# Attention and two expert layers on eight cores: the first loads in another order, with two waits between them

## The chip, the cores and the metric

The kernel runs on all 8 cores of one Trainium2 chip as one program. Each core works on its own share and exchanges nothing with the others; the cores share the memory that the inputs come from. The time of a run is device microseconds of the slowest core. The time before is the median of 3 runs, 407.55 us (406.04 to 407.83). One further run was profiled; it took 406.84 us, and the span from its first to its last instruction on the slowest core (core 1) is 404.9 us.

An engine has its own instruction queue and works through it in order: PE (matrix products; PEld is its weight load), DVE (vector), ACT (scalar functions), POOL (general vector work), SP (which here only issues transfers). Engines meet at semaphores: an instruction waits until a count is reached, and what stands behind it on its engine waits too.

## The reference

```
x = x + attention(layernorm(x))        # W_qkv and W_proj divided by their spectral estimates sigma
x = x + moe(layernorm(x))              # 8 experts, top 2, and a shared expert of twice the width
x = x + gate(layernorm(x))             # x * softplus(W1 x) * (W2 x . W3 x)
x = x + moe(layernorm(x))              # the same weights again
```

x is 2 x 2048 x 256 in float32. Attention is causal with 16 heads of 16. For each of the two weights, `sigma = v W u2` with `v = W u / |W u|` and `u2 = W^T v / |W^T v|`, where u is an input vector.

## The kernel before, in words

Four cores share one of the two sequences. Core r of the four owns every fourth row (512 queries), and computes keys and values of all 2048 rows itself. The 2048 rows come in four chunks of 512 (chunk 0 to chunk 3), each a tile `xs` of 128 partitions by 4 by 256; there are three such tiles, and chunk 3 takes the tile of chunk 0. The core's own rows are the tile `x` and stand first in the order: `SEQ = ("q", 0, 1, 2, 3)`, so that load n = 0 is the own rows and loads n = 1 to 4 are chunks 0 to 3. Each chunk is 512 KB.

Products are taken in float32 split into a high and a low part (three matmuls for one product, lines 943 to 945). So a weight block passes ACT (high part, `projection_high`, line 777) and POOL (low part, `projection_low`, line 643) before PE may use it. The weight W_qkv comes in three blocks of 256 columns: query columns (block 0), key columns (block 1) and value columns (block 2), each 256 KB.

For each n the chain through the engines is this. DVE takes statistics of the rows (lines 1302 to 1311) as soon as the load has landed; POOL makes 1/std and the shift from them (`inverse_std`, lines 620 and 624); ACT normalises in place (line 760); PE transposes into PSUM (line 963); ACT copies the high part (`split_high`, line 739) and DVE takes the low part (`split_low`, line 1325) to `xt`; PE projects to keys or queries in two halves m (`project`, line 976); ACT and DVE split the result to `kst` (lines 801 and 1330); SP stores it or copies it on (lines 515, 521, 503).

The order on each engine is written out by hand, and the change touches what waits in it:

- DVE: statistics of n = 0 and 1, `split_low(0)`, statistics of n = 2 (chunk 1), then for n = 0 on: `keys_low(n, 0)`, `split_low(n + 1)`, `keys_low(n, 1)`, statistics of n + 3. So while statistics of chunk 1 wait for their load, `split_low(1)` stands behind them, and PE waits for that with the projection of chunk 0.
- ACT: high part of block 0, normalise n = 0, `split_high(0)`, high part of block 1, normalise n = 1, high part of block 2 (the value columns), and only then the loop with the query halves of `kst`, `split_high(1)` and normalise n = 2.
- POOL: `inverse_std(2)`, low part of the value columns, three small operations on the value tile, `inverse_std(3)`, then the product of W_qkv and u (`prod`, line 665), which waits for all six loads of the u vectors and W_proj (`s_u` at 6 * 16), then `inverse_std(4)` and the second product (line 668).
- SP: the first loads (lines 480 to 492), then chunk 3, which waits until chunk 0 has been transposed (line 494), then the stores: both halves of the queries go to memory (line 515), SP waits until the first store has landed, and loads the queries back in another layout with six transfers (`load_queries(0)`, line 503); then chunk 0's keys are copied into the key tile `kp` with six transfers (`first_group`, line 521), which PE needs for its first score product for the running maxima (line 1062).

ACT's queue also issues transfers: the key mask rows go into two partitions of `kp` from a row in memory, 16 rows of 8 KB (line 784), once that row has landed.

The loads of the change are these lines of SP's queue:

```
load_x(0); load_w(0); load_x(1); load_w(1); load_w(2); load_x(2); load_x(3)
ub <- u_qkv (to 128 partitions), ub <- u_proj (to 128 partitions)
wait s_wpz;  wp_raw <- W_proj, four transfers
wait s_tr;   load_x(4)
```

Of the kernel before, what the change touches and what calls it, by code (L numbers as in the profile page):

```python
# [221 lines left out]
def build(nc, xk_in, xq_in, krow_in, live_in, wqkv_in, uqkv_in, sqkv_in, wproj_in, uproj_in, sproj_in,  # L222
# [11 lines left out]
    with ctx:  # L234
# [3 lines left out]
        def sem(name):  # L238
            return ctx.enter_context(nc.semaphore(name))
# [166 lines left out]
        s_x = [sem(f"s_x{n}") for n in range(NSEQ)]  # L406
# [58 lines left out]
        def _(sp):  # L465
            xk_v = xk_in.rearrange("(c t p) d -> c p t d", t=TPC, p=P)

            def load_x(n):
                if SEQ[n] == "q":
                    sp.dma_start(x[:, :, :], xq_in.rearrange("(t p) d -> p t d", p=P)).then_inc(s_x[n], 16)  # L470
                else:
                    sp.dma_start(xs[xs_of[n]][:, :, :], xk_v[SEQ[n]]).then_inc(s_x[n], 16)
# [3 lines left out]
            def load_w(n):  # L476
                cols = slice(n * D, (n + 1) * D)
                sp.dma_start(wq[:, :, cols], wq_v[:, :, cols]).then_inc(s_w[n], 16)
# [2 lines left out]
            load_w(0)  # L481
            load_x(1)
            load_w(1)
            load_w(2)
            load_x(2)
            load_x(3)
            sp.dma_start(ub[:, 0:3 * D], uqkv_in[None, :].to_broadcast([P, 3 * D])).then_inc(s_u, 16)
            sp.dma_start(ub[:, 3 * D:4 * D], uproj_in[None, :].to_broadcast([P, D])).then_inc(s_u, 16)
            wp_v = wproj_in.rearrange("(g h d) n -> h d g n", h=HPG, d=HD)
# [239 lines left out]
        def _(act):  # L729
# [114 lines left out]
            for k in range(NSTEP):  # L844
                g, j, _, end = STEPS[k]
                w0, _ = step_cols(k)
                if k >= PRING:
                    act.wait_ge(s_pv, k - PRING + 1)
                if joined(k):
                    act.wait_ge(s_s2, 2 * k + 2)  # L850
                    both = ps2[j % 2][:, :, :].rearrange("p r (s c) -> p (r s) c", c=MINW)
                    act.activation(pr[k % PRING][:, :, w0:end], both[:, :, w0 - end + MINW:MINW],  # L852
                                   ACT.Exp, scale=exp_scale[:, 0:1]).then_inc(s_ex2, 2)
                else:
                    for r in range(2):
                        act.wait_ge(s_s2, 2 * k + r + 1)
                        act.activation(pr[k % PRING][:, 2 * r:2 * r + 2, w0:CH], ps2[r][:, :, w0:CH],  # L857
                                       ACT.Exp, scale=exp_scale[:, 0:1]).then_inc(s_ex2, 1)
                for i in SLOTS[k]:
                    if STREAM[i][1] == "turn":  # L860
                        transposed_max(i)
                if k in PREP:
                    piece_high(PREP[k])
                g, at = g - 1, k - g * KT
                if g >= 0 and at == (F_HIGH if g < NG - 2 else F_HIGH_NEXT):
                    act.wait_ge(s_am, g + 1)
                    act.activation(ah[g][:, :], rdb[:, :], ACT.Copy).then_inc(s_ah, 1)
                if k == HALF_HIGH_AT:
                    last_high(0)
                if k == LN0_HIGH:  # L870
                    split_high(NSEQ)
# [68 lines left out]
        def _(pe):  # L940
# [124 lines left out]
            def scores(k, r):  # L1065
                g, j, _, end = STEPS[k]
                _, c0 = step_cols(k)
                if j == 0 and r == 0:
                    pe.wait_ge(s_m[g], 16)

                if joined(k):
                    if r == 0:
                        pe.wait_ge(s_ex2, 2 * (k - 1) + (not joined(k - 1)))
                elif j > 0:
                    pe.wait_ge(s_ex2, 2 * (k - 1) + r + 1)
                elif k > 0:
                    pe.wait_ge(s_ex2, 2 * (k - 1 + r))
                keys_ = kp[0:ROWS, HPG // 2 * g + r, j * P:(j + 1) * P]
                if joined(k):

                    to = ps2[j % 2][:, r, :].rearrange("p (s c) -> p s c", c=MINW)[:, :, c0 - end + MINW:MINW]
                    mm = pe.matmul(to, keys_, qp[g % RING][0:ROWS, r:HPG:2, c0:end], start=True, stop=True)  # L1082
                else:
                    for s in range(2):
                        mm = pe.matmul(ps2[r][:, s, c0:CH], keys_, qp[g % RING][0:ROWS, query_place(2 * r + s), c0:CH],  # L1085
                                       start=True, stop=True)
                if not joined(k):
                    mm.then_inc(s_s2, 1)
                elif r == 1:
                    mm.then_inc(s_s2, 2)  # L1090
# [648 lines left out]
```

## Time and profile before

| | us |
|---|---|
| median of 3 runs | 407.55 (406.04 to 407.83) |
| profiled execution | 406.84 |
| its span, slowest core | 404.9 |
| spans of the 8 cores | 402.4 to 404.9 |
| PE busy, share of the span | 376.7 (93%) |
| DVE, ACT, POOL busy | 264.6, 223.4, 151.8 |

The difference of the profiled execution and its span, 1.9 us, lies around the instructions. In the page's chain of work that ended last, each step is followed back to what released it; 75% of the span are on PE in it. The busy share of PE over forty equal slices is low only at the start, where the first loads have not landed:

```profile
PE   0679889999999999999999999999999999999996
DMA  6866848269612002030073000000000000000000
```

One digit is a slice of 10.1 us, in tenths.

### The profile page before, as it was taken

The numbers are of one execution on the slowest core, as the hardware profiler recorded it, in microseconds if no ns is written. First come the engines' busy times: TensorE is split into PE (matmuls) and PEld (weight loads), VectorE is DVE, ScalarE is ACT, GpSimd is POOL, SyncE is SP. The second block draws the span as 40 slices with busy tenths as digits, with TensorE's granted clock in tenths as the row PEclk, the third lists the DMA queues.
The fourth block names the chain that finished last, engine by engine and source line by source line (L and its number), as shares of the span: only waits on it lengthen the run. The fifth ranks groups of instructions, "written<-read, shape, count | busy, mean of one in ns | idle before, by whom it ended". The sixth has DMA issues, their size and how long they took to land.

```text
span 404.9 us, 7499 instructions; the slowest of 8 cores (402.4 to 404.9 us)
## 1 busy us (share of the span) xinstructions
PE 376.7 (93%) x2786; PEld 304.0 (75%) x2786; DVE 264.6 (65%) x654; ACT 223.4 (55%) x390; POOL 151.8 (37%) x216
## 2 busy tenths in 40 slices
PE   0679889999999999999999999999999999999996
PEld 0458778675555564555488999999999999999995
DVE  2377756788888988926337876576945688464433
ACT  1658534257777777768857753546354464443330
POOL 6465034044523543552157590131431414322331
PEclk9989989759999999999999999999999999999999
DMA  6866848269612002030073000000000000000000
GB/s 167 196 199 182 253 124 170 50 182 231 130 40 80 1 3 81 1 123 36 0 185 145 1 2 2 0 2 2 1 2 2 0 2 2 0 16 13 0 2 26
DMA packets 14167, 26.87 MB, mean 66 GB/s; under 512 B 3275, under 2 KB 7716, under 8 KB 13732
## 3 DMA queue, kind: packets, MB, share of 16 engines
q1 hardware_dynamic: 13522, 26.22, 24.2%
q8 instruction: 22, 0.36, 0.4%
q10 hardware_dynamic: 610, 0.18, 0.3%
q14 instruction: 13, 0.11, 0.1%
HBM read 18.99 MB, written 5.78 MB: 61 GB/s over the span
## 4 chain that ended last, share of the span: by engine, by line
PE 75%; DVE 13%; ACT 6%; issue 3%; DMA 2%; POOL 1%; DVEq 0%; ACTq 0%; POOLq 0%
PE bank L1062 9%; PE ps L943 9%; PE ps L944 8%; PE ps L945 8%; PE bank L1105 6%; PE bank L943 6%; PE ps L1082 5%; PE bank L945 5%; PE bank L944 5%; PE ps L1085 4%; DVE part L1403 3%; PE bank L1108 2%; PE ps L963 2%; DMA x<-xq_in 2%; DVE hf L1636 1%
## 5 line engine op out<-in xcount | busy, mean ns | idle before, releaser
L943 PE MATMUL ps<-xtf,whi 128*128 128x256 f32 x320 | 91.2, 285 | 1.4 <-DVE hf L1636 1.4
L944 PE MATMUL ps<-xtf,whi 128*128 128x256 f32 x320 | 90.5, 283 | 0.0
L945 PE MATMUL ps<-xtf,w_lo 128*128 128x256 f32 x320 | 90.5, 283 | 0.0
L726 POOL TENSOR_TENSOR hh<-hf,hh 128x512 fp32r<-128x512 f32 x30 | 39.4, 1314 | 107.7 <-ACT hh L919 107.7
L1062 PE MATMUL bank<-kp,qp 97*128 97x512 f32 x144 | 60.3, 455 | 3.2 <-DVE part L1403 1.8
L943 PEld LDWEIGHTS ps<-xtf,whi 128*128 128x128 f32 x320 | 61.3, 192 | 2.2 <-POOL w_lo L629 1.0
L944 PEld LDWEIGHTS ps<-xtf,whi 128*128 128x128 f32 x320 | 61.4, 192 | 0.0
L945 PEld LDWEIGHTS ps<-xtf,w_lo 128*128 128x128 f32 x320 | 61.4, 192 | 0.0
L919 ACT ACTIVATE hh<-hf 128x512 fp32r<-128x512 f32 x40 | 25.3, 632 | 63.2 <-DVE hf L1636 63.1
L1403 DVE TENSOR_REDUCE part<-bank 128x1 f32<-128x512 f32 x84 | 53.8, 685 | 8.8 <-PE bank L1062 8.6
L1636 DVE SCALAR_TENSOR_TENSOR hf<-ps,b,sil 128x256 f32<-128x256 f32 x80 | 35.0, 478 | 37.0 <-PE ps L945 23.9
L857 ACT ACTIVATE pr<-ps,exp_scale 128x1024 f32<-128x1024 f32 (+7 forms) x48 | 42.1, 925 | 17.0 <-PE ps L1085 16.8
L1558 DVE SCALAR_TENSOR_TENSOR x<-bank,gate,x 128x256 f32<-128x256 f32 x80 | 34.9, 478 | 20.8 <-PE bank L945 20.8
L629 POOL TENSOR_TENSOR w_lo<-w_raw,whi 128x256 fp32r<-128x256 f32 x60 | 45.5, 780 | 5.7 <-ACT whi L747 5.6
L909 ACT ACTIVATE sil<-ps,b 128x256 f32<-128x256 f32 x80 | 33.3, 468 | 24.1 <-PE ps L945 23.8
L943 PE MATMUL bank<-whi,hh 128*128 128x256 f32 x160 | 46.6, 292 | 0.0
L852 ACT ACTIVATE pr<-ps,exp_scale 128x1024 f32<-128x1024 f32 (+7 forms) x48 | 38.0, 802 | 14.9 <-PE ps L1082 14.1
L1062 PEld LDWEIGHTS bank<-kp,qp 97*128 97x128 f32 x144 | 28.2, 204 | 23.3 <-DVE part L1403 13.0
L944 PE MATMUL bank<-w_lo,hh 128*128 128x256 f32 x160 | 45.3, 283 | 0.0
L945 PE MATMUL bank<-whi,hh 128*128 128x256 f32 x160 | 45.2, 283 | 0.0
L693 POOL TENSOR_SCALAR_AFFINE_SELECT pr<-pr 128x128 f32<-128x128 f32 x64 | 20.9, 330 | 62.6 <-ACT pr L857 39.0
L1400 DVE CUSTOM_DVE_ANT_0 bank<-bank,mask_max 128x512 f32<-128x512 f32 x60 | 40.4, 713 | 4.6 <-PE bank L1062 4.1
(217 smaller groups left out, 698.7 us busy)
## 6 DMA issues: line engine op xcount, KB each, us to landing
w_raw<-wffn_in SPq DMA_DIRECT2D x10, 768.0 KB, 7.6
k_split<-kst SPq DMA_DIRECT2D x8, 512.0 KB, 4.1
kp<-k_split SPq DMA_DIRECT2D x6, 512.0 KB, 14.7
xs<-xk_in SPq DMA_DIRECT2D x4, 512.0 KB, 12.4
qp<-q_split SPq DMA_DIRECT2D x24, 64.0 KB, 3.9
kp<-kst SPq DMA_DIRECT2D x24, 64.0 KB, 2.1
kp<-k_split SPq DMA_DIRECT2D x3, 384.0 KB, 7.4
q_split<-kst SPq DMA_DIRECT2D x2, 512.0 KB, 3.3
```

Of the source, the lines that this page charges most:

```text
L629: pool.tensor_tensor(piece_of(wlo, wd_lo, piece), piece_of(wraw, wd_raw, piece), piece_of(whi, wd_hi, piece).bitcast(f32), ALU.subtract).t ...
L726: pool.tensor_tensor(hh[u % HRING][1][:, :, :], hf[u % 2][:, :, :], hh[u % HRING][0][:, :, :].bitcast(f32), ALU.subtract).then_inc(s_hlo, 1)
L852: act.activation(pr[k % PRING][:, :, w0:end], both[:, :, w0 - end + MINW:MINW], ACT.Exp, scale=exp_scale[:, 0:1]).then_inc(s_ex2, 2)
L857: act.activation(pr[k % PRING][:, 2 * r:2 * r + 2, w0:CH], ps2[r][:, :, w0:CH], ACT.Exp, scale=exp_scale[:, 0:1]).then_inc(s_ex2, 1)
L943: pe.matmul(out_ap, lh, rh, start=start, stop=False)
L944: pe.matmul(out_ap, lh, rl, start=False, stop=False)
L945: return pe.matmul(out_ap, ll, rh, start=False, stop=stop)
L1062: pe.matmul(psum[:, :], qp[g % RING][0:MROW, query_place(h), s * P:(s + 1) * P], kp[0:MROW, (HPG * g + h) // 2, c * CH:(c + 1) * CH], star ...
L1400: dve.tensor_tensor_reduce(out=ring[i % RING][:, :], in0=ring[i % RING][:, :], in1=mask_max[:, :], scale=1.0, scalar=-3e38, op0=ALU.add, o ...
L1403: dve.tensor_reduce(part[g % 2][:, h, s, c:c + 1], ring[i % RING][:, :], AX.X, ALU.max).then_inc(s_mx, 1)
L1558: i = dve.scalar_tensor_tensor(xs_, py[u % 2][:, t * D:(t + 1) * D], gate[ph % 2][:, t, e:e + 1], xs_, ALU.mult, ALU.add)
L1636: i = dve.scalar_tensor_tensor(hf[u % 2][:, k, :], ps2[u % 2][:, 1, k * HALF:(k + 1) * HALF], b13[:, 1, KC * e + k:KC * e + k + 1], sil[u ...
```

## The change

Chunk 1 is issued ahead of the value columns. SP then waits for chunk 0 to have landed before it issues chunk 2 and the value columns, and waits for chunk 1 to have landed before it issues the u vectors and, behind them, W_proj. Nothing is removed: the same loads fill the same tiles and count the same semaphores, and no other engine's program is touched.

```
             load_w(0)
             load_x(1)
             load_w(1)
+            load_x(2)
+
+            sp.wait_ge(s_x[1], 16)
+            load_x(3)
             load_w(2)
-            load_x(2)
-            load_x(3)
+            sp.wait_ge(s_x[2], 16)
             sp.dma_start(ub[:, 0:3 * D], ...).then_inc(s_u, 16)
             sp.dma_start(ub[:, 3 * D:4 * D], ...).then_inc(s_u, 16)
```

## Rows read from the trace of the kernel before

**Rows 1.** The page: busy time by engine, and the chain's shares by engine.
```profile
PE 376.7 (93%) x2786; PEld 304.0 (75%) x2786; DVE 264.6 (65%) x654; ACT 223.4 (55%) x390; POOL 151.8 (37%) x216
PE 75%; DVE 13%; ACT 6%; issue 3%; DMA 2%; POOL 1%; DVEq 0%; ACTq 0%; POOLq 0%
```

**Rows 2.** Timeline of PE, core 1: start, length, line, count, idle before and releaser.
```profile
24.93 0.76 PE L943 MATMUL bank<-xt,wq_hi 128*128 128x512 f32 x1 [2.64 <-DVE xt L1325]
...
31.18 0.47 PE L943 MATMUL bank<-xt,wq_hi 128*128 128x512 f32 x1 [1.03 <-issue]
...
37.77 0.63 PE L1062 MATMUL bank<-kp,qp 97*128 97x512 f32 x2
```

**Rows 3.** Timeline of DVE, core 1.
```profile
21.01 1.41 DVE L1302 BATCH_NORM_STATS2 stats<-xs 128x6 f32<-128x256 f32 x4 [5.05 <-DMA xs<-xk_in]
...
23.61 1.21 DVE L1325 TENSOR_TENSOR xt<-ps,xt 128x1024 fp32r<-128x1024 f32 x1
```

**Rows 4.** Timeline of ACT, core 1.
```profile
17.09 0.61 ACT L777 ACTIVATE wq_hi<-wq 128x512 fp32r<-128x512 f32 x1
19.04 0.60 ACT L801 ACTIVATE kst<-bank 128x512 fp32r<-128x512 f32 x1 [1.34 <-PE bank L945]
20.75 1.03 ACT L739 ACTIVATE xt<-ps 128x1024 fp32r<-128x1024 f32 x1 [1.11 <-PE ps L963]
```

**Rows 5.** Timeline of SP's transfer queue, core 1: time to issue them, count.
```profile
7.01 1.20 SPq L487 DMA_DIRECT2D ub<-uqkv_in  x1
8.25 0.79 SPq L488 DMA_DIRECT2D ub<-uproj_in  x1
9.09 3.97 SPq L492 DMA_DIRECT2D wp_raw<-wproj_in  x4
20.75 0.39 SPq L472 DMA_DIRECT2D xs<-xk_in  x1
27.31 2.65 SPq L503 DMA_DIRECT2D qp<-q_split  x6
```

**Rows 6.** Transfer issues, core 1, by stretch: chunk 1; first query store. Size, issue to landing.
```profile
xs<-xk_in SPq DMA_DIRECT2D x1, 512.0 KB, 16.2
...
q_split<-kst SPq DMA_DIRECT2D x1, 512.0 KB, 3.6
```

**Rows 7.** Transfer queues, core 1, 11 to 13 us: packets, MB, share of 16 engines.
```profile
q10 hardware_dynamic: 4, 0.03, 6.0%
```

**Rows 8.** The same view, 13 to 18 us (q1 is SP's queue, q10 ACT's).
```profile
q1 hardware_dynamic: 660, 0.81, 86.5%
q10 hardware_dynamic: 10, 0.08, 10.8%
```

**Rows 9.** The same view, 21.8 to 23.8 us.
```profile
q1 hardware_dynamic: 533, 0.54, 82.9%
```

**Rows 10.** Busy time in stretches, core 1: PE, PEld, DVE, ACT, POOL, granted clock, DMA, GB/s.
```profile
18.00:21.00 3.00, 3.00 (x13) 2.61 (x12) 0.00 (x0) 0.85 (x2) 0.00 (x0) 1.00 0.38 65
...
24.00:26.00 2.00, 1.07 (x3) 0.92 (x4) 2.00 (x4) 1.50 (x4) 1.92 (x4) 0.60 0.71 257
```

**Rows 11.** Timeline of PE, core 6.
```profile
23.25 0.47 PE L943 MATMUL bank<-xt,wq_hi 128*128 128x512 f32 x1 [1.50 <-DVE xt L1325]
...
28.18 0.47 PE L943 MATMUL bank<-xt,wq_hi 128*128 128x512 f32 x1 [1.05 <-issue]
...
36.43 0.70 PE L1062 MATMUL bank<-kp,qp 97*128 97x512 f32 x2 [1.52 <-DMA kp<-kst]
```

**Rows 12.** Timeline of SP's transfer queue, core 6.
```profile
27.28 2.65 SPq L503 DMA_DIRECT2D qp<-q_split  x6
```

**Rows 13.** Spans by core, granted clock.
```profile
core 2: 404.8 us, clock 0.979
...
core 6: 403.7 us, clock 0.979
```

**Rows 14.** Line 1062, core 2: ns min/median/max, first and last start.
```profile
L1062 PE MATMUL bank<-kp,qp x144: 389/398/796, 38.9 to 169.9; 97*128 97x512 f32 x144
```

**Rows 15.** Timeline of POOL, core 1.
```profile
28.74 3.50 POOL L665 TENSOR_TENSOR prod<-wq,ub 128x1536 f32<-128x1536 f32 x1
33.76 1.01 POOL L620 TENSOR_TENSOR rstd<-vare,mhalf 128x4 f32<-128x4 f32 x1 [1.52 <-DVE vare L1311]
```

## The prediction

> **What bounds the kernel now.** I read the page first: PE is busy 93% of the span, and 75% of the chain that ended last is on it [rows 1]. A change of the first loads touches no PE work, so it can only take idle time out of the first 40 us. Next the timeline of that stretch, engine by engine. PE stands 2.64 us before the projection of chunk 0 at 24.93, released by DVE's low part (line 1325) [rows 2]. That low part ran at 23.61, late because DVE had stood 5.05 us for chunk 1 and took its statistics first, from 21.01 [rows 3]. ACT had the high part ready at 20.75 + 1.03 = 21.78 [rows 4]. So on core 1 the landing of chunk 1, 16.2 us after its issue [rows 6], holds the path by 23.61 - 21.78 = 1.83 us.
>
> Then the transfers. From 18 to 21 us the engines are 38% busy and move 65 GB/s while chunk 1 is still missing [rows 10]: a few engines hold the rest of it. In 13 to 18 us, the stretch of the u loads, ten packets of ACT's queue take 10.8% of 16 engines over 5 us, 8.64 / 10 = 0.86 us each; in 11 to 13 us four take 6.0% of 32, 0.48 us each [rows 7, 8]. A packet of SP's queue takes 82.9% of 32 / 533 = 0.050 us in a quiet stretch [rows 9]. The long ones are the key mask rows for two partitions, and what lies behind them on their engines is late. The Trainium skill, "DMA: Bandwidth & Descriptors", section "Rules for kernel authors", says that a slowest dimension below 16 confines a transfer to that many engines; the 38% at 65 GB/s agree with few engines at work. By that rule alone the tail would stay, and the sum would be the third rival's.
>
> Last, another core as a natural trial. On core 6 PE reached the same projection at 23.25 after 1.50 us and the next one at 28.18, 3.00 us before core 1 [rows 2, 11]. Yet its first score product came at 36.43, only 1.34 us before core 1's 37.77, after 1.52 us of waiting for keys copied by SP, and its span is 403.7 against 404.9 [rows 11, 13]. Behind chunk 1 there is a second limit, SP's queue.
>
> **Chunk 1 earlier.** No instruction goes. Chunk 1's packets come ahead of the value columns' (256 KB, 1 KB rows, 16 an engine): 16 x 0.050 = 0.8 us, from 21.0 to 20.2, if all else stays. Held u loads may also give the mask packets their shorter time. If the two engines carry seven each after 13 us, that is 7 x (0.86 - 0.48) = 2.7 us, and chunk 1 lands near 17.5. Nothing shows that the u loads are the cause; the two only fall together. Bounds: 20.2, and some 15 (the mask rows short throughout and the engines otherwise empty). I take 17.3, nearer the short time, since the later traffic is smaller. DVE is idle from the end of its first low part to 21.01, so the statistics move into a gap at no cost, and the low part follows ACT: gain 1.83 us on PE.
>
> **Value columns held.** They go out after chunk 0's landing, behind chunk 2; on a late engine 32 + 16 packets stand between chunk 1 and their end, 48 x 0.050 = 2.4 us: 17.3 + 2.4 = 19.7. Behind them on ACT stand their high part (0.61), the query half (0.60) and the high part at 20.75 [rows 4]. They are free up to 20.75 - 0.61 - 0.60 = 19.54; I cost them at nothing, and each us past 19.54 takes one us from the gain. The gain is gone at 21.4. PE uses them only behind the projection at 31.18 [rows 2], so on POOL only `inverse_std(3)` behind it could be late, and that has the same ACT work as cover.
>
> **Chunk 2 held.** It is needed by DVE only after the second query half; with 17.3 + 1.6 = 18.9 at the latest engine it has several us. Nothing.
>
> **u vectors and W_proj held.** Six issues took 1.20 + 0.79 + 3.97 = 5.96 us [rows 5] with full queues. They move behind chunk 1's landing, and chunk 3 and the query stores stand behind them on SP. POOL wants them at 28.74, and 1.52 us of idle follow before the next std [rows 15], so they are covered until about 30. If that cover goes, `inverse_std(4)` and the normalising of chunk 3 are late by the excess. The issues cost nothing while they end before chunk 3's old issue at 20.75 [rows 5]: from 17.3 that leaves 3.45 us, 0.58 an issue; chunk 3's own issue took 0.39. At the old 5.96 they end at 23.3 and chunk 3 goes 2.5 us later.
>
> **SP's second limit.** Queries come back once the first store has landed, 27.31 on core 1 (issue 23.7 + 3.6) [rows 5, 6]. On core 6, 27.28 led to the score product at 36.43: 9.15 us of copies [rows 11, 12]. So core 1 can't have it before 27.31 + 9.15 = 36.46, 1.31 us before the present 37.77, unless the store lands earlier. Its issue can be earlier by the 1.83, but its packets queue behind u, W_proj and chunk 3. Those 0.79 MB at 0.81 MB in 5 us [rows 8] take 4.9, chunk 3 and the store 2 x 0.52 MB at 0.27 MB/us [rows 9] 3.9. With 1 us to start, the store lands 9.8 us after chunk 1: 27.1. I take 27.3, as now. Bounds: 24.8 (chunk 1 at 15) and 30 (at 20.2).
>
> **Sum.** Path gain 1.83, cut by SP to 1.31. Own time 406.84 - 1.31 = 405.5. The median of the runs is 0.71 above the profiled execution, so 407.55 - 1.31 = 406.2. PE's stage from one projection to the next took 6.25 us on core 1 and 4.93 on core 6 [rows 2, 11]; core 1's granted clock was 0.60 there, between 1.2 and 2.4 GHz, after it had stood 2.64 us [rows 10]. If the shorter wait spares that, 1.32 us more are there on PE, but SP's limit swallows them. Bounds of the sum: -3.15 (1.83 + 1.32, SP's limit gone) and +3.1 (below). A measurement of this kernel tells 0.5%, about 2 us, from no change.
>
> **Rivals.** *A: all of it passes.* Chunk 1 lands near 15, the store near 24.8, and PE keeps its clock: 37.77 - 3.15 = 34.62 against SP's 24.8 + 9.15 = 33.95. Then 407.55 - 3.15 = 404.4. For it: the mask packets need only 0.48 us where the u loads don't run [rows 7]. Against it: it needs every core to be that quick, as the slowest counts.
>
> *B: no change.* The slowest core is set later. Core 2 begins its scores at 38.9, 1.1 us after core 1, and still ends level at 404.8 [rows 13, 14]: a start that is 1 us off can vanish in what follows. Against it: core 6's 1.34 us lasted as 1.2. 407.5.
>
> *C: the holds cost more (slower).* One mechanism, the wait for chunk 1 on SP: if the mask packets stay at 0.86 us, chunk 1 lands at 20.2. The value columns land at 22.6, ACT's high part ends 22.6 + 0.61 + 0.60 + 1.03 = 24.84 instead of 21.78, and with 1.21 for the low part [rows 3] PE starts at 26.1, 1.2 us later than now. On SP, u and W_proj go out from 20.2. With the old 5.96 us chunk 3 goes at 26.2; the query store behind it, landing 5 us later at 31.4, gives 31.4 + 9.15 = 40.6, 2.8 us late. It decides from chunk 1 landing past 18.6, where SP's limit reaches today's 37.77 (18.6 + 9.8 + 9.15 = 37.6). Price 1.2 to 3.1, 2.2 in the middle: 409.8. For it: the late engines are there now and the change leaves the mask load alone. Against it: the u loads then no longer run beside the mask packets. The Trainium skill speaks for this rival: the same page and section would have transfers issued early and waited for late, because the fixed cost then hides; this change does the reverse with eight transfers. The trace doesn't settle it: with all loads issued early DVE still stood 5.05 us [rows 3].
>
> **How the numbers follow.** Forecast 0.38, A 0.24, B 0.22, C 0.16. The forecast with its own spread of 0.8 either way is 405.4 to 407.0. Leaving out the outer part of A and of C gives 404.2 to 409.2. Faster by over 0.5% means below 405.5: most of A (0.19) and the lower edge of the forecast (0.06), 0.25. Slower means above 409.6: a little over half of C, 0.10. The rest, 0.65, is within 0.5%.
>
> **What would show it.** DVE's wait at the statistics of chunk 1 ends near 17 and names the load no more ahead of the low part; ACT's high part of the value columns has no idle of its own ending later than 19.5; PE's projection of chunk 0 starts near 23.1; SP's query loads start near 27.3; PE waits for copied keys at its first score product, near 36.5. Chunk 1 landing after 18.6, or ACT standing for the value columns past 21.4, would make the forecast wrong to the slow side; query loads before 25.5, to the fast side.

## The result, and the profile after

The changed kernel is slower: the ratio of its time to that of the kernel before is 1.0077, with a 95% interval of 1.0057 to 1.0096. Medians over 21 runs each are 410.12 us after and 406.27 us before; the ratio leaves out executions in which the cores of one die ran at a lower clock than the others, so it is smaller than the ratio of the medians, and 406.27 x 1.0077 = 409.4 us is the time to compare with. The forecast was 406.2 us (404.2 to 409.2), worked out from a time before of 407.55: as a change, 1.3 us less was forecast and some 3.1 us more was measured.

The profiled execution took 411.36 us. Lines of this kernel stand three higher than before. The page, first the span, then PE's busy time, the clock by slices, the shares of the chain and the group of the score products:

```profile
span 409.4 us, 7499 instructions; the slowest of 8 cores (402.2 to 409.4 us)
...
PE 378.4 (92%) x2786; PEld 305.5 (75%) x2786; DVE 265.0 (65%) x654; ACT 222.8 (54%) x390; POOL 151.8 (37%) x216
...
PEclk9998789859999999999999999999999999999999
...
PE 70%; DVE 11%; DMA 7%; ACT 5%; issue 3%; SPq 2%; POOL 0%; DVEq 0%; ACTq 0%
...
L1065 PE MATMUL bank<-kp,qp 97*128 97x512 f32 x144 | 60.7, 458 | 7.8 <-DMA kp<-kst 4.9
```

Against [rows 1], DMA has gone from 2% of the chain to 7%, and the score products have 4.9 us of idle time ahead of them that a transfer into the key tile ended. Next the cores:

```profile
core 1: 403.4 us, clock 0.977
...
core 6: 409.4 us, clock 0.971
core 7: 404.9 us, clock 0.978
```

Seven of eight cores stand where they stood, 402.2 to 404.9 us. One core, 6, is 5.7 us longer than before [rows 13], and the slowest core is the time. So the question is what happened on it. (It is no property of that core: in other executions of this kernel the longest is core 4, 5 or 7, with 408.4 to 409.8 us.) SP's transfer queue on core 6:

```profile
17.65 0.34 SPq L490 DMA_DIRECT2D ub<-uqkv_in  x1
18.03 0.43 SPq L491 DMA_DIRECT2D ub<-uproj_in  x1
18.51 1.83 SPq L495 DMA_DIRECT2D wp_raw<-wproj_in  x4
20.39 0.43 SPq L472 DMA_DIRECT2D xs<-xk_in  x1
21.59 3.08 SPq L518 DMA_DIRECT2D q_split<-kst  x2
30.55 2.65 SPq L506 DMA_DIRECT2D qp<-q_split  x6
```

The second hold ends at 17.65, chunk 1's landing. From there the u vectors, W_proj, chunk 3 and the two query stores go out in 7 us, one right behind the other. The query load, which waits for the first store, starts at 30.55, 3.3 us later than the 27.28 of [rows 12]. The transfer issues of 18 to 32 us (size, median us from issue to landing) say where that went:

```profile
q_split<-kst SPq DMA_DIRECT2D x2, 512.0 KB, 8.6
xs<-xk_in SPq DMA_DIRECT2D x1, 512.0 KB, 8.9
```

In the kernel before the same view of core 6 has 5.0 and 5.6 us. The busy time in stretches shows it from the side of the DMA engines (columns as in [rows 10]); first after, then before, both core 6:

```profile
14.00:18.00 4.00, 4.00 (x13) 3.32 (x14) 0.35 (x2) 1.19 (x3) 0.33 (x1) 1.00 0.20 45
...
22.00:26.00 4.00, 2.96 (x17) 2.60 (x18) 3.93 (x13) 3.14 (x7) 1.64 (x5) 1.00 1.00 169
...
40.00:44.00 4.00, 4.00 (x12) 3.12 (x12) 1.41 (x4) 0.58 (x1) 0.00 (x0) 0.50 0.78 255
```

```profile
14.00:18.00 4.00, 1.62 (x4) 1.36 (x5) 1.23 (x1) 3.98 (x7) 2.21 (x3) 1.00 0.93 183
...
22.00:26.00 4.00, 2.75 (x16) 2.43 (x17) 3.93 (x14) 3.27 (x7) 3.07 (x7) 1.00 1.01 353
...
40.00:44.00 4.00, 3.09 (x17) 2.37 (x16) 3.53 (x7) 1.04 (x2) 0.00 (x0) 1.00 0.78 258
```

From 14 to 18 us, while SP waits for chunk 1, the engines are 20% busy (93% before). The bytes that ran there before now run from 22 to 26 us, in the stretch of the query store: all engines busy, at 169 GB/s, where the store had 353 GB/s around it. The hold has moved traffic out of an empty stretch into the one stretch where somebody waits. The end of the chain on PE, core 6:

```profile
39.63 1.19 PE L1065 MATMUL bank<-kp,qp 97*128 97x512 f32 x2 [4.92 <-DMA kp<-kst]
40.62 0.63 PE L946 MATMUL bank<-xt,wq_hi 128*128 128x512 f32 x1
```

The first score product starts at 39.63 against 36.43 [rows 11], 3.2 us later, after 4.92 us of standing. In 40 to 44 us the granted clock is then 0.50, the 1.2 GHz level, where before it was 1.00: the matmul at 40.62 takes 0.63 us, and its like in the kernel before took 0.39. The second score product is 6.0 us late (46.65 against 40.64), and the last one of this line 5.8 (174.62 against 168.85). So 3.2 us late at the first product have become the 5.7 us of the end by 47 us, and the 2.8 us more arose in the stretch at the lower clock.

A late product does not cost this by itself. On core 7 the first product comes at 40.33, later than on core 6 and 3.0 us later than before. But PE had no stand for copied keys there, the clock in 40 to 44 us was 1.00, and the span is only 1.4 us longer than before (404.9 against 403.5).

### The profile page after: what moved, and what is told of

It is laid out like the page before. It is cut to its first block, busy times and chain, and to the rows that moved or that the text cites. A ratio compares the mean times of both kernels' runs of the same rounds, so it can differ in the third digit from the quotient of the medians.

```text
span 409.4 us, 7499 instructions; the slowest of 8 cores (402.2 to 409.4 us)
## 1 busy us (share of the span) xinstructions
PE 378.4 (92%) x2786; PEld 305.5 (75%) x2786; DVE 265.0 (65%) x654; ACT 222.8 (54%) x390; POOL 151.8 (37%) x216
## 4 chain that ended last, share of the span: by engine, by line
PE 70%; DVE 11%; DMA 7%; ACT 5%; issue 3%; SPq 2%; POOL 0%; DVEq 0%; ACTq 0%
PE bank L1065 9%; PE ps L946 8%; PE ps L947 8%; PE ps L948 8%; PE bank L1108 6%; PE ps L1085 5%; PE bank L946 5%; PE bank L948 5%; PE bank L947 5%; PE ps L1088 4%; DVE part L1406 2%; DMA wq<-wqkv_in 2%; PE bank L1111 2%; DMA q_split<-kst 2%; DMA xs<-xk_in 2%
## 5 line engine op out<-in xcount | busy, mean ns | idle before, releaser
L912 ACT ACTIVATE sil<-ps,b 128x256 f32<-128x256 f32 x80 | 33.3, 467 | 24.2 <-PE ps L948 23.8
L696 POOL TENSOR_SCALAR_AFFINE_SELECT pr<-pr 128x128 f32<-128x128 f32 x64 | 20.9, 331 | 62.4 <-ACT pr L860 38.7
```

## The experiments

Fourteen kernels, each timed beside the kernel before. The expectations write TensorE, VectorE, ScalarE, GpSimd and SyncE for PE, DVE, ACT, POOL and SP. Which loads stand ahead, and which are held (ratio to the kernel before, 95% interval):

| order | no hold | first hold (for chunk 0) | second hold (for chunk 1) | both |
|---|---|---|---|---|
| as before | 1 | | | |
| chunk 1 ahead of the value columns | 0.9973 (0.9961 to 0.9985) | | 1.0103 (1.0071 to 1.0134) | |
| chunks 1 and 2 ahead of them | 1.0011 (1.0000 to 1.0023) | 1.0009 (0.9996 to 1.0022) | 1.0064 (1.0042 to 1.0087) | 1.0077 (1.0057 to 1.0096) |

**Chunk 1 ahead, nothing held.**

```
             load_w(1)
-            load_w(2)
             load_x(2)
+            load_w(2)
             load_x(3)
```

> The kernel before with one thing of the change: chunk 1's load stands ahead of the value columns' load, and nothing is held. Theory 1 (the holds cost, by two deliveries that come late: the value columns, for which ScalarE stood 3.7 to 5.8 us in the changed kernel, and the query store, whose landing took 8.9 us on its slowest core): no hold, so little of it. ScalarE waits for the value columns under 2 us, the high part starts before 19.5 us, load_queries(0) starts within 0.5 us of before on each core, ratio 0.998 to 1.002. Theory 2 (the order itself costs: the value columns behind chunk 1 are late without any hold): ScalarE waits 3 us or more, the high part starts at 20 us or later, ratio 1.004 to 1.008. Theory 3 (the first score products wait for the key mask's 8 KB packets, which take their time whatever the loads do): nothing of it moves, ratio 0.998 to 1.002; tells 2 from the others only.

Measured 0.9973, just below theory 1's range: this part of the change is a gain, some 1.1 us. Chunk 1's place is not the loss. Theory 1's number for ACT was wrong, though: six cores stood 2.7 to 4.8 us for the value columns, and the time fell all the same. ACT on core 2, the slowest here:

```profile
22.07 0.63 ACT L777 ACTIVATE wq_hi<-wq 128x512 fp32r<-128x512 f32 x1 [4.78 <-DMA wq<-wqkv_in]
```

**The first hold alone.** The order of the whole change; the u vectors and W_proj go out right behind.

```
             load_w(1)
-            load_w(2)
             load_x(2)
+            sp.wait_ge(s_x[1], 16)
             load_x(3)
+            load_w(2)
```

> The change without its second hold: chunk 2 and the value columns held for chunk 0, the u vectors and the projection weight issued right behind them. Theory 1a (of the two late deliveries the value columns carry the loss): ScalarE waits for them 3 us or more as in the changed kernel, and the ratio is 1.006 to 1.010. Theory 1b (the query store carries it, because the u vectors, the projection weight and chunk 3 are still in the queue when it is issued): ScalarE waits as before it, but the u vectors and the projection weight are gone by 22 us, the query store lands within 5.5 us of its issue on every core, and the ratio is 0.998 to 1.003. Theory 2 (order alone): 1.004 to 1.008, equal to the kernel with the order alone.

Measured 1.0009, in theory 1b's range. Of the two late deliveries the value columns alone do not bring the loss: ACT stood 1.6 to 7.0 us for them here, much as in the changed kernel (3.7 to 5.8), and the time is that of before. The query load followed the store's issue by 3.1 to 4.5 us on every core.

**The second hold alone, in the first order.**

```
             load_w(1)
-            load_w(2)
             load_x(2)
+            load_w(2)
             load_x(3)
+            sp.wait_ge(s_x[2], 16)
```

> The change without its first hold: chunk 1 ahead of the value columns, and only the u vectors and the projection weight held, for chunk 1. Theory 1a (value columns): they are issued some 5 us earlier than in the changed kernel, ScalarE waits under 2 us for them, ratio 0.998 to 1.003. Theory 1b (query store): the u vectors, the projection weight and chunk 3 still stand ahead of the query store, on the slowest core it takes 7 us or more to land, that core's first score product is at 39 us or later against 36.1 to 38.9 before, ratio 1.005 to 1.010.

Measured 1.0103, just above theory 1b's range and far from theory 1a's. One wait takes the kernel from 0.9973 to 1.0103. The profiled execution, 408.25 us, is the mildest of this kernel (median 411.98), and even in it PE waited 1.8 to 5.0 us for copied keys on seven of eight cores; SP and PE on core 7, the slowest, show the pattern of the changed kernel's core 6 again:

```profile
17.26 0.34 SPq L488 DMA_DIRECT2D ub<-uqkv_in  x1
...
20.46 4.41 SPq L516 DMA_DIRECT2D q_split<-kst  x2
30.89 2.65 SPq L504 DMA_DIRECT2D qp<-q_split  x6
```

```profile
39.81 1.19 PE L1063 MATMUL bank<-kp,qp 97*128 97x512 f32 x2 [5.03 <-DMA kp<-kst]
```

**The price of a late query load.** The kernel before with one wait ahead of `load_queries(0)`.

```
                 if c == "q":
                     stored(n * KC)
+                    sp.wait_ge(s_klo, KC + 2)
                     load_queries(0)
```

> The kernel before with one wait more: SyncE issues load_queries(0) only when the low parts of the query and key pass have gone three products further (s_klo at KC+2), so that this load starts some 3 us later on every core; nothing else is changed. It prices the delay itself. Theory 1b (the query load's start sets the first score product, and a stall of TensorE there is followed by a lower granted clock): the first score product moves by the delay, some 3 us, to 40 us or later, the granted clock falls in the stretch behind it on most cores, and the time rises by more than the delay, 4 to 6 us, ratio 1.010 to 1.015. Rival (the delay alone, with no clock behind it): 2.5 to 3.5 us, 1.006 to 1.009. Rival (the score products wait for the key mask, not for the queries): under 1 us, 0.999 to 1.002.

Measured 1.0156 (1.0133 to 1.0179), 6.3 us: theory 1b's direction, just above its range, and neither rival's. The query loads start at 29.8 to 32.6 us instead of 26.5 to 28.4. On core 3 the first score product comes at 41.47, 4.3 us later than its 37.15 before, and the span is 411.3 against 403.1, 8.2 us longer. The stretches of core 3 behind it:

```profile
40.00:44.00 4.00, 2.53 (x6) 2.08 (x7) 1.41 (x4) 0.07 (x1) 0.00 (x0) 0.58 0.89 298
44.00:48.00 4.00, 4.00 (x19) 3.60 (x19) 0.69 (x1) 1.62 (x2) 0.00 (x0) 0.57 0.67 198
```

In the kernel before both stretches of this core have a granted clock of 1.00. So a late query load alone reproduces a loss of this kind. How much of the delay is paid depends on the clock behind it. Core 5 has the same delay, 4.3 us (40.87 against 36.53), after a stand of 2.79 us where core 3 stood 3.05. But its clock did not fall, and its span is 3.1 us longer (405.5 against 402.4), not 8.2. The same stretches of core 5:

```profile
40.00:44.00 4.00, 3.13 (x19) 2.77 (x20) 1.78 (x5) 0.73 (x2) 0.00 (x0) 1.00 1.00 293
44.00:48.00 4.00, 3.09 (x19) 2.44 (x18) 3.39 (x8) 1.50 (x2) 0.00 (x0) 1.00 0.79 221
```

**Is it the store's place behind the held loads?** First those loads moved to the far side of everything, behind chunk 0's key copies, with POOL's `inverse_std(4)` ahead of the products with u; with the first hold, and without any.

```
+            def load_u():
...
                     first_group(n * KC, c)
                 store_split(n * KC)
+                if n == 1:
+                    load_u()
```

> The change with its first hold, but the u vectors and the projection weight are not held for chunk 1; they are issued behind the query store, the query load and chunk 0's key copies (some 34 us), and GpSimd takes chunk 3's standard deviation ahead of the products with u, so that nothing but those products waits for them. They come later than in the changed kernel, but no longer ahead of the query store in the queue. Theory 1 (what costs is that the held loads stand ahead of the query store): the query store lands within 4.5 us of its issue on every core, TensorE does not wait for kp ahead of the first score product by more than 2 us, ratio 0.995 to 1.001. Rival (u and the weight late cost in themselves, through the products, the weight norms and what is scaled by them): ratio 1.005 or more, with an idle TensorE between 50 and 80 us.

> The order of the change without its holds (chunk 1 ahead of the value columns), and the u vectors and the projection weight behind chunk 0's key copies as in the kernel of the same call with the first hold. Theory 1: query store within 4.5 us on every core (5.3 to 5.5 us on the cores of the order-alone kernel where TensorE waited for kp), some 0.5 to 1 us less than the order alone, which was 0.9973: ratio 0.993 to 0.998. If the value columns' landing (19.5 to 22.3 us with the order alone) sets the slowest core, not the query store: as the order alone, 0.996 to 0.999.

Measured 1.0115 (1.0100 to 1.0129), the rival's number, and 1.0102 (1.0083 to 1.0122), above both of its expectations. The head went much as theory 1 says: without a hold the query load followed the store by 2.8 to 5.3 us (over 4.5 on three cores), and the first score product came at 34.0 to 36.8 us, earlier than the 36.4 to 38.9 of before. The gain was given back later. POOL and PE of the kernel without a hold, core 0:

```profile
43.34 3.48 POOL L669 TENSOR_TENSOR prod<-wq,ub 128x1536 f32<-128x1536 f32 x1 [10.39 <-DMA wp_raw<-wproj_in]
```

```profile
54.41 1.40 PE L1065 MATMUL bank<-kp,qp 97*128 97x512 f32 x2 [3.38 <-DVE part L1406]
```

The products with u start at 43.34 instead of 27.57 us, ACT reduces them late, DVE's key halves wait for ACT, and PE stands 3.38 us. So u may not be late by that much, and these two runs say little of the store. Then the same loads right ahead of the query store, and right behind it, in both kernels with chunk 1 ahead and nothing held (in short; the lines where the loads stood are gone):

```
             load_x(NSEQ - 1)
+            ub <- u_qkv; ub <- u_proj; wp_raw <- W_proj x4     # ahead of the store
```

```
                 if c == "q":
+                    ub <- u_qkv; ub <- u_proj; wp_raw <- W_proj x4     # behind the store
                     stored(n * KC)
                     load_queries(0)
```

> The order of the change without its holds; the six loads of the u vectors and the projection weight stand right ahead of the query store in SyncE's order, behind chunk 3's load (issued at 18.5 to 21.4 us with the order alone). Theory 1 (what costs in the change is that these loads are still in the queue when the query store is issued): the dose is larger than in the change, since on every core all of them stand ahead of the store. Store to query load 7 us or more on most cores, the query load at 29 us or later on at least half of them, first score product 39 us or later there, ratio 1.008 to 1.016. Rival (the second hold costs in another way than by the store): the query load within 1 us of the order alone (26.1 to 28.6 us), ratio 0.997 to 1.003.

> As the other kernel of this call, but the six loads stand right behind the two query stores and ahead of the wait for their landing and of the query load; later than in the changed kernel by some 6 us and before the products with u would wait long (GpSimd came to them at 28.7 us before). Theory 1: the store lands within 4.5 us on every core, the query load starts by 27.5 us, but its bytes are behind the six loads in the queue, some 2 to 3 us at the rates of this stretch; ratio 0.998 to 1.006, and well below the kernel with the loads ahead of the store. Rival (u and the weight late cost in themselves, as in the two kernels with these loads behind chunk 0's key copies, at 1.010 and 1.012): 1.006 to 1.012, equal to or above the kernel with the loads ahead of the store.

Ahead: 1.0155 (1.0134 to 1.0177), the larger loss that theory 1 asked for. All eight cores wait 2.5 to 5.1 us for copied keys. Behind: 1.0134 (1.0118 to 1.0151), more than either theory said. Late products with u are not what costs here: with the loads behind the store they start at 31.8 to 35.8 us, but between 36 and 90 us PE's only stands of over 1 us are those for copied keys, 2.9 to 5.6 us on all eight cores. The transfer issues of core 6 ahead of it (18 to 36 us) and of core 0 behind it (20 to 36 us):

```profile
q_split<-kst SPq DMA_DIRECT2D x2, 512.0 KB, 7.5
...
qp<-q_split SPq DMA_DIRECT2D x6, 64.0 KB, 2.5
```

```profile
q_split<-kst SPq DMA_DIRECT2D x2, 512.0 KB, 4.0
...
kp<-kst SPq DMA_DIRECT2D x7, 64.0 KB, 5.8
ub<-uqkv_in SPq DMA_DIRECT2D x1, 384.0 KB, 7.4
qp<-q_split SPq DMA_DIRECT2D x6, 64.0 KB, 7.5
```

With the six loads ahead of it, the store takes 7.5 us and the query load 2.5; with them behind, the store takes 4.0, and the query load 7.5 and the key copies 5.8. The delay falls on whatever stands behind those loads in SP's queue. The Trainium skill, "DMA: Bandwidth & Descriptors", section "Queues, rings and completion order", says that each DMA engine takes one queue's descriptors in ring order; these rows agree. Neither of these two places is free for them: both lie on the path to the first score product.

**The mask rows.** The key mask's load goes to two partitions [rows 7, 8]. Two of its eight head pairs stay where the load was (4 of 16 rows of 8 KB); six are issued by ACT behind its sums of the weight norms.

```
-            act.dma_start(kp[PROW:ROWS, :, :].bitcast(f32), row_s[:, None, :].to_broadcast([2, NPAIR, N])).then_inc(s_krow, 16)
+            act.dma_start(kp[PROW:ROWS, 0:2, :].bitcast(f32), row_s[:, None, :].to_broadcast([2, 2, N])).then_inc(s_krow, 16)
...
                     sig_sums()
+                    act.dma_start(kp[PROW:ROWS, 2:NPAIR, :].bitcast(f32), row_s[:, None, :].to_broadcast([2, NPAIR - 2, N])).then_inc(s_krow2, 16)
...
+                    if g == 1:
+                        pe.wait_ge(s_krow2, 16)
```

> The order of the change without its holds, and the key mask's load in two parts: two of eight head pairs (4 of 16 packets of 8 KB) where it was, six behind ScalarE's sums of the weight norms, with a semaphore of their own. Theory 3 (the mask's packets, which keep two DMA engines of sixteen for 0.8 to 1.0 us each, hold up chunk 1 and the value columns, as each needs all sixteen engines): value columns 2 us or more earlier than the 19.5 to 22.3 us of the order alone, ratio 0.991 to 0.996. Rival (the mask's packets fall in with the other traffic, and the value columns wait for the bytes ahead of them): landings within 1 us, ratio 0.996 to 0.999.

> The changed kernel whole, with the key mask's load in two parts as in the kernel of the same call with the order alone. Theory 1 (the query store behind the held u vectors and weight): the store still takes 7 us or more on the slowest core, since it comes from what is ahead of it in SyncE's queue and not from the mask: ratio 1.003 to 1.008. Theory 3 (the mask's packets are the root: with them gone chunk 1 and the value columns land some 2 us earlier, the holds end earlier, and the held loads are through before the query store is issued): ratio 0.996 to 1.002.

> The kernel before with the key mask's load in two parts, and nothing of the change. With the order alone the split took the ratio from 0.9973 to 0.9933, with the whole change from 1.0077 to 0.9991. Theory 3 (the mask's packets on two engines hold up every load that needs all sixteen, in whatever order the loads stand): 0.991 to 0.996, so that order and split together are no better than the split alone. Rival (the split helps only where chunk 1 or the value columns are late by the new order or the holds): 0.997 to 1.001.

With chunk 1 ahead 0.9933 (0.9912 to 0.9954), with the whole change 0.9991 (0.9970 to 1.0011), with the kernel before 0.9963 (0.9941 to 0.9984). Theory 3 was right for the first two: with chunk 1 ahead ACT waits for the value columns on one core alone, 0.32 us, and theory 1's 1.003 or more for the changed kernel was wrong. Its loss is gone, since what the second hold waits for comes sooner. For the kernel before the value lies between the two expectations. SP's queue in the changed kernel with the split, core 6 (this execution took 404.19 us; the median is 406.43):

```profile
12.40 0.34 SPq L491 DMA_DIRECT2D ub<-uqkv_in  x1
...
18.94 3.01 SPq L519 DMA_DIRECT2D q_split<-kst  x2
24.71 2.65 SPq L507 DMA_DIRECT2D qp<-q_split  x6
```

Chunk 1 has landed by 12.40 us, and by 13.9 on every core, where the changed kernel has 12.9 to 18.5; the six loads are mostly through before the store, and the query load starts at 24.71 instead of 30.55. Fewer bytes do not explain it: the 96 KB that went away are 0.6 us at the 0.81 MB in 5 us of [rows 8], and chunk 1 came 5.25 us sooner on core 6. The Trainium skill's rule that a slowest dimension below 16 confines a transfer to that many engines ("DMA: Bandwidth & Descriptors", "Rules for kernel authors") agrees with this effect; which engines carried the rows no view here shows. Against the order with the split, the holds and chunk 2's place together still cost 0.9991 - 0.9933, some 0.6%. Whether chunk 1 ahead gains anything beside the split stays open: 0.9933 and 0.9963 have overlapping intervals. The kernel with chunk 1 ahead, nothing held, and the mask split has the lowest ratio here: 404.24 us against 406.64, faster than both kernels.

**Chunk 3 behind the store**, on top of that kernel.

```
-            sp.wait_ge(s_tr, xs_of.index(xs_of[NSEQ - 1]) + 1)
-            load_x(NSEQ - 1)
...
                 if c == "q":
+                    sp.wait_ge(s_tr, xs_of.index(xs_of[NSEQ - 1]) + 1)
+                    load_x(NSEQ - 1)
                     stored(n * KC)
                     load_queries(0)
```

> The order of the change without its holds, the key mask in two parts, and chunk 3's load behind the two query stores instead of right ahead of them. With the order and the split the store took 4.8 to 5.8 us to the query load. Theory 1 (loads that stand ahead of the store in the queue delay it): the store takes 3.5 us or less, the query load starts 1.5 us earlier (22 to 25 us against 23.3 to 27.0), ratio 0.988 to 0.992. Rival (chunk 3 late makes VectorE wait for it, or its bytes delay the query load as much as they delayed the store): 0.992 to 0.997, with the first score product within 0.5 us of 31.7 to 36.3.

Measured 0.9946 (0.9928 to 0.9965), the rival's number. The issues of core 2 (18 to 30 us):

```profile
q_split<-kst SPq DMA_DIRECT2D x2, 512.0 KB, 3.4
qp<-q_split SPq DMA_DIRECT2D x6, 64.0 KB, 4.3
```

Without this edit they are 4.6 and 2.6: what the store gains the query load gives back, as with u behind the store.

**What the first hold is worth, and the second in the order of the change.** Both orders differ in chunk 2 as well, which the first runs had left mixed.

```
             load_w(1)
-            load_w(2)
             load_x(2)
             load_x(3)
+            load_w(2)
+            sp.wait_ge(s_x[2], 16)     # in the second kernel only
```

> The whole new order of the change without either hold: chunk 1 and chunk 2 ahead of the value columns, then the u vectors and the projection weight, all issued at once. The kernel with the order alone had left chunk 2 behind the value columns (0.9973); the one with the first hold alone had this order and 1.0009. Theory 1 (holds cost, order does not): 0.996 to 0.999, equal to chunk 1 alone ahead, so that the first hold itself is worth some 0.3%. Rival (chunk 2 ahead of the value columns is what the first-hold kernel lost by, since ScalarE stood up to 7.0 us for them there): 1.000 to 1.003, and ScalarE waits for the value columns 4 us or more on most cores.

> The change without its first hold only: the whole new order, and the u vectors and the projection weight held for chunk 1. Theory 1 (the second hold carries the loss, whatever the order of chunk 2 and the value columns): 1.006 to 1.012, the query load at 28.5 us or later on at least three cores, TensorE waiting 1.5 us or more for the copied keys ahead of the first score product on those. Rival (in this order the value columns are late enough to hide the late query load, and the loss of the change needs both holds): 0.999 to 1.005.

Measured 1.0011, the rival's number, and 1.0064, theory 1's. With nothing held the whole order already has 1.0011: chunk 2 ahead of the value columns costs 0.38%, the difference to 0.9973, and the first hold nothing (1.0009). ACT stands 3.1 to 6.3 us for the columns on all eight cores; core 4, the longest:

```profile
22.01 0.63 ACT L777 ACTIVATE wq_hi<-wq 128x512 fp32r<-128x512 f32 x1 [6.33 <-DMA wq<-wqkv_in]
```

The second hold adds 0.53% in this order. On core 0, its slowest, PE stood as in the changed kernel (one of the three cores with a late query load, 6, waited only 1.18 us):

```profile
38.95 1.20 PE L1063 MATMUL bank<-kp,qp 97*128 97x512 f32 x2 [4.44 <-DMA kp<-kst]
```

The change in parts, taken in this order: chunk 1 ahead -0.27%, chunk 2 ahead of the value columns +0.38%, the first hold -0.02%, the second on top of it +0.68%; 0.77% in all. Each step is uncertain by some 0.1 to 0.2%, and they depend on one another: with chunk 1 alone ahead the second hold costs 1.30%; why it is more there is open.

## Why the prediction was wrong, by its own steps

**Chunk 1 earlier: near in time, in part by luck.** It was to land at 17.3 us; it landed between 12.9 and 18.5, at 17.65 on core 6, and on two cores ahead of the bound of 15. The held u loads were to give the mask rows their 0.48 us. In 13 to 18 us of core 3, where u went out only at 18.48, nine packets of ACT's queue still took 7.1% of 16 engines over 5 us, 0.63 us each:

```profile
q10 hardware_dynamic: 9, 0.06, 7.1%
```

That is shorter than the 0.81 of core 3 before (nine in 9.1%), but not 0.48. On the two cores where u went out at 12.89 and 13.19, into this very stretch, 1 and 5, the same view has:

```profile
q10 hardware_dynamic: 9, 0.06, 6.4%
```

```profile
q10 hardware_dynamic: 11, 0.08, 12.0%
```

That is 0.57 and 0.87 us each, with the u loads beside them both times. So the u loads can be at most part of what makes them long; what the rest is the runs do not show. That the mask rows hold up chunk 1 was right; the split shows it.

**Value columns at no cost: failed.** They were to land at 19.7 and were free up to 19.54, with the gain gone at 21.4. ACT's wait for them ended between 19.65 and 23.17, on core 1 at 21.81:

```profile
21.81 0.63 ACT L780 ACTIVATE wq_hi<-wq 128x512 fp32r<-128x512 f32 x1 [4.42 <-DMA wq<-wqkv_in]
```

By the step's own rule 21.81 - 19.54 = 2.27 takes away all of the 1.83; PE reached the projection of chunk 0 at 25.20 there, against 24.93 [rows 2]. The mis-sized term is the 48 packets of 0.050 us behind chunk 1, a row from a quiet stretch [rows 9]: on core 1 the columns came 8.9 us behind chunk 1 instead of 2.4. (On cores 3, 4 and 6, where chunk 1 was late itself, it was 2.0 to 2.2.) It is not the hold that makes them late: the whole order without holds has its columns at 20.9 to 22.3 us too, and with chunk 1 alone ahead six cores have them at 19.7 to 22.3. It is their place behind the chunks together with the mask rows, which this sum left out: in the whole change with the split ACT waits for them on one core alone, 0.78 us. The late columns reach further than this step saw. On all eight cores the query store goes out 1.94 us behind the start of their high part, so on cores 1, 5 and 7 only at 23.75 to 25.11.

Core 1, on which the sum was made, did end 1.5 us sooner (403.4 against 404.9), near the forecast 1.31, but not by its path: its first score product is at 37.89 against 37.77. Its granted clock in 52 to 60 us was 1.00, where before it was 0.89 and 0.68. That agreement is luck.

**u and W_proj held at no cost, the store as now: failed, and this is the larger part.** The issues did end before chunk 3's old time (20.34 us on core 6), and POOL's wait for them, 1.21 us, was covered, both as forecast. But the store was to land 9.8 us behind chunk 1. On cores 0, 2, 3 and 4 the query load started 10.4 to 10.5 us behind it, and on core 6 it took 30.55 - 17.65 = 12.9. The term was nearly right on those four (on cores 1, 5 and 7 the store itself went out late, as above); the slowest of eight sets the time. The bound for it was 30; the value taken was 27.3. The excess begins with the held loads: W_proj's took 6.3 us from issue to landing on core 6, and 4.1 to 5.4 on the four. Why the same bytes took longer there the runs do not show.

**SP's second limit: right.** On core 6 the query load plus 9.15 gives 30.55 + 9.15 = 39.70; measured 39.63.

**The price of lateness: too low.** A late product was priced one for one. Where the granted clock fell behind the stall, 3.2 us became 5.7 on core 6, and 4.3 became 8.2 on core 3 of the kernel with late queries; where it did not fall, 4.3 us cost 3.1 (core 5 there). The forecast had seen this fall at one place [rows 10] and counted it only as a possible gain.

Of the rivals, C named the mechanism of the loss, SP's wait for chunk 1 and then a late store, and a price of 2.2 (1.2 to 3.1) against some 3.1 measured. It was given 0.16, with the condition that chunk 1 lands past 18.6 us. On no core did it in this execution (18.48 at the latest), so the agreement in the price is partly luck: C's landing at 20.2 did not come, and it had no fall of the clock. (In its sum, 26.2 + 5 is 31.2 and not 31.4, and the upper price of 3.1 is not added up.) With the 12.9 us of core 6 in place of 9.8, the same sum decides from 37.77 - 9.15 - 12.9 = 15.7. The Trainium skill's rule to issue transfers early and wait late ("DMA: Bandwidth & Descriptors", "Rules for kernel authors"), named beside C, agrees in its direction with all three pairs of the second hold (+0.53%, +0.68%, +1.30%), and does not show in the first (-0.02%). What the traces show behind the second is a place in the queue, not a fixed cost.

## What to carry to other kernels

A hold moves a transfer's bytes, it does not remove them: before adding one, find the stretch into which they go, and who has a transfer in the same queue there. Between loads, the order may be changed freely only up to the first reader that gets its data later; and a transfer into a few partitions may be worth cutting to what its first reader needs: here its early rows held up the wide loads queued beside it. A bound that holds on a typical core is not enough when the slowest of eight cores is the time: take the worst core's row, and price a stall of PE above its length where the clock may fall behind it.

## What was not expected of the hardware

A stand of 4.92 us of PE on core 6 was followed by a granted clock of 0.50 over 40 to 44 us, and matmuls of 0.63 us instead of 0.39; after the 1.52 us of the same place before [rows 11], the clock in 40 to 44 us was 1.00. The length of this stand alone does not tell it: in the kernel with late queries 2.66 us on core 1 was followed by 0.57 over 40 to 44 us, and 2.79 us on core 5 by 1.00. And full DMA engines can move half the bytes: 22 to 26 us of core 6 has a share of 1.00 at 169 GB/s with the loads of u and W_proj in it, and 1.01 at 353 GB/s without them.
